# One tile of the next phase ahead of an attention's last but one product with V, and a ring of four PSUM banks for its last transposed scores

## Chip, cores and metric

One NeuronCore of a Trainium2 chip runs the whole program. The metric is the device time of one execution in microseconds. The kernel is written instruction by instruction: every engine has its own list, and semaphores tie the lists together.

## What is computed

The input is X, 4 sequences of 512 tokens with 256 features. Six parts follow each other, each on a layernorm of X and each added to X:

```python
x = x + 0.5 * ffn(layernorm(x))        # 688 hidden, weights from a 16 entry table
x = x + attn0(layernorm(x))            # 16 heads of 16, causal, position bias
x = x + 0.5 * ffn(layernorm(x))
x = x + 0.5 * moe(layernorm(x))        # 16 routed experts (top 4) and 2 shared
x = x + attn1(layernorm(x))            # 16 query heads, 4 key/value heads, rope
x = x + 0.5 * moe(layernorm(x))

p = softmax(mask(q @ k.T * scale + bias)); ctx = p @ v; out = ctx @ Wout
```

Everything is float32. A product is made of three passes over numbers split into a high and a low half (`three_passes`, lines 225 to 229).

## The kernel before

The phases run in the order `ffn0, attn0, ffn1, moe0, attn1, moe1`, behind a stage that builds the weights of the ffn. `attn_phase` serves both attentions. It works in 16 steps y, each for one batch and four heads (`NQ` = 16). A step has these parts:

- "S" (line 1736): plain scores on TensorE, in banks 0 to 3. VectorE takes their row maxima (line 1622).
- "NMT" and "MROW": the maxima are transposed (line 1745), copied by ScalarE (line 1542), and sent by a DMA to a row of `QZ`, so that the second scores come out with the maximum subtracted.
- "ST" (line 1758, with the causal mask by lines 1762 and 1770): transposed scores, keys on the partitions. A step has 11 bankfuls (`NB`), in six groups `GROUPS` of two, the last of one. ScalarE turns each bankful into exponentials in `PT` (line 1551), a ring of 13.
- "PV" (line 1786): 32 small matmuls multiply the step's exponentials with V. It waits for all 11 exponentials.
- "NORM" on VectorE (lines 1634 to 1648): transpose, reciprocal, product, and every second step a transposition back. "CTX": ScalarE's high half `CTXH` (line 1558) and GpSimd's low half `CTXL` (line 1509).
- "OUT" (lines 227 to 229, with `AW` and `CTXH`): the output projection of a batch in two halves. "XADD" (line 1667) adds each to X.

All engines walk one list, `core`, sorted by a hand written slot and rank of each event (`put`). At its end TensorE's order is: ST of step 14 from its second group on, with the transposed maxima of step 15 between, ST of step 15's group 0 (two bankfuls), PV 14, ST of step 15's groups 1 to 5 (nine bankfuls), PV 15, then `block.next.first_pe(pe)` (line 1791), then both halves of OUT of the last batch. There is no S left in this stretch.

`first_pe` is the next phase's function marked `@block.first`. It runs the next phase's first two tiles, which need nothing of this attention's last batch. For the ffn a tile is `up(pe, 0, 4 * occ, m)`: gate and up products, 12 matmuls, in banks m % 2 and 2 + m % 2. For the moe it is `up(pe, b, par, s, k)`: 6 matmuls, in bank 1 + k % 3; the router's 4 matmuls go to bank 0. The two tiles exist only where `occ` is 1: in ffn1, behind attn0, and in moe1, behind attn1. What follows them in the next phase's own list is its third tile (ffn1) or the sum of the router's logits (moe1).

The bank of the transposed scores is given by `st_bank(m)`, m = 11 y + n. Up to m = 157 it alternates between 4 and 5. From `SHARED_FROM` = 158 (the fifth bankful of step 14) it turns through banks 0 to 5, since the plain scores have ended. Banks 6 and 7 serve PV, OUT and the transposed maxima. `st_bank_free` makes TensorE wait for the exponential of the last bankful that was in the bank, or, for a bank not yet used so, for all row maxima (`A["smax"]`).

In moe1 the load of most of the weights (line 606, SP queue) waits for the last PV of attn1.

Of the kernel before, what the change touches and what calls it, by code (L numbers as in the profile page):

```python
# [104 lines left out]
def kernel_program(nc, t, out):  # L105

    with ExitStack() as top:
# [537 lines left out]
        def ffn_phase(phase, occ, WG, WD, PT0, tables, e0, att=None, moe=None):  # L645
# [7 lines left out]
            with ExitStack() as ctx:  # L653
# [35 lines left out]
                @block.sync  # L689
                def _(sp):  # L690
                    if att:
                        memory_free(sp)
                        att.load(sp)
                    if moe:
                        sp.wait_ge(a0["x"], 2 * BATCHES)
                        moe.load_consts(sp)
                        moe.load_tiles(sp, range(MT))
# [9 lines left out]
                def up(pe, u, s, m):  # L707
                    w = FW[m]
                    if m == FT - 1:
                        up_rest(pe, u, s)  # L710
                        return
                    for gu, (done, freed) in enumerate((("gate", "silu"), ("up", "h"))):
                        pe.wait_ge(fs[freed], ring(s, FT, m, 2))
                        if s == 0 and m == 0 and gu == 1:
                            tables.wait_most(pe)
                        if m == 1 and gu == 0:
                            pe.wait_ge(fs["h"], ONE + s * FT)
                        dst = PS[0:w, 2 * gu + m % 2, :]
                        cols = slice(gu * FULL + m * P, gu * FULL + m * P + w)
                        for f in range(DH):  # L720
                            mm = three_passes(pe, dst, WG[:, 0, f, cols], WG[:, 1, f, cols],
                                              XH[:, u, f, :], XL[:, u, f, :], f == 0, f == DH - 1)
                        mm.then_inc(fs[done], 1)
# [1 line left out]
                FIRST = 2 if occ else 0  # L725

                @block.first
                def _(pe):
                    pe.wait_ge(xl_ready, 4 * phase * DH + DH)
                    for m in range(FIRST):  # L730
                        up(pe, 0, 4 * occ, m)

                @block.tensor
                def _(pe):
# [129 lines left out]
        def moe_phase(phase, occ, e0, mw, att=None):  # L864
# [4 lines left out]
            with ExitStack() as ctx:  # L869
# [46 lines left out]
                @block.sync  # L916
                def _(sp):
                    def gate_rows(s, r):
                        n = s * RT + r
                        if r == 0:  # L920
                            sp.wait_ge(ms["gf"], s + 1)
                            sp.dma_start(gates_out[s % 2], GF[GROW:GROW + NR, s % 2, :]).then_inc(ms["gd"], 16)
                            sp.wait_ge(ms["gd"], 16 * (s + 1))
                        if r >= NG or s > 4 * occ:
                            sp.wait_ge(ms["h"], ONE + n - NG + 1)
                        for e_, p0, p1 in pieces(r):
                            sp.dma_start(GB[p0:p1, n % NG, :],
                                         gates_out[s % 2, e_].partition_broadcast(p1 - p0)).then_inc(ms[f"gb{n % NG}"], 16)

                    for b, par, s, e, g in STEPS:  # L930
                        if b == 0 and mw.ready < MT:
                            sp.wait_ge(a1["pv"], BATCHES * QUADS)
                            mw.load_tiles(sp, range(mw.ready, MT))
                        if b == 1 and att:
                            sp.wait_ge(x_updated, x_events(phase))
                            att.load(sp)
                        for r in range(RT):
                            gate_rows(s, r)
                    if phase == len(PHASES) - 1:
                        for b in range(BATCHES):  # L940
                            for jj in range(2):
                                sp.wait_ge(x_updated, ONE + 2 * (e0 + b) + jj + 1)
                                sp.dma_start(out[b].rearrange("(j p) d -> p j d", p=P)[:, 2 * jj:2 * jj + 2, :],
                                             X[:, b * TT + 2 * jj:b * TT + 2 * jj + 2, :]).then_inc(stored, 16)
                        sp.wait_ge(stored, 16 * 2 * BATCHES)
# [207 lines left out]
                FIRST = 2 if occ else 0  # L1153

                @block.first
                def _(pe):
                    b, par, s, e, g = STEPS[0]
                    pe.wait_ge(xl_ready, g * DH + DH)
                    for k in range(FIRST):
                        up(pe, b, par, s, k)  # L1160
                        if k == 0:
                            pe.wait_ge(ms["ct_lo"], occ + 1)
                            router(pe, s, par)

                @block.tensor
                def _(pe):
# [56 lines left out]
        def attn_phase(phase, first_layer, att, PT=None, moe=None):  # L1223
# [12 lines left out]
            with ExitStack() as ctx:  # L1236
# [39 lines left out]
                GROUPS = ((0, 1), (2, 3), (4, 5), (6, 7), (8, 9), (10,))  # L1276


                SHARED_FROM = NB * (NQ - 2) + 4

                def st_bank(m):
                    return 4 + m % 2 if m < SHARED_FROM else (m - SHARED_FROM) % 6

                def st_bank_free(pe, m):
                    before = [n for n in range(max(m - 8, 0), m) if st_bank(n) == st_bank(m)]
# [17 lines left out]
                def maxima(i):  # L1303
                    return sum(READS) * ((i + 1) // NU) + sum(READS[:(i + 1) % NU])
# [366 lines left out]
                def _(pe):  # L1671
# [5 lines left out]
                    for x in core:  # L1677
# [69 lines left out]
                        if x[0] == "ST":  # L1747
                            y, group = x[1:]
                            a, r = divmod(y, QUADS)
                            if group == 0:  # L1750
                                pe.wait_ge(A[f"row{y % 2}"], 16 * (y // 2 + 1))
                            for n in GROUPS[group]:
                                m = NB * y + n
                                st_bank_free(pe, m)
                                for pr, kt, c0, heads in BANKFULS[n]:
                                    z, w = 4 * r + 2 * pr, SEQ - kt * P
                                    dst = PS[:, st_bank(m), c0:c0 + len(heads) * w].rearrange("p (h n) -> p h n", n=w)
                                    pe.matmul(dst, KS[:, kidx(a, z), kt * P:(kt + 1) * P],  # L1758
                                              QZ[:, z + heads[0]:z + heads[-1] + 1, kt * P:SEQ], start=True, stop=False)
                                    if len(heads) == 1:  # L1760
                                        continue
                                    mm = pe.matmul(dst[:, :, 0:P], IDB[:], MTB[:].unsqueeze(1).broadcast_to([P, 2, P]),
                                                   start=False, stop=True)
                                    last = (pr, kt, c0, heads) == BANKFULS[n][-1]
                                    if last:
                                        mm.then_inc(A["st"], 1)
                            for n in GROUPS[group]:
                                for pr, kt, c0, heads in BANKFULS[n]:
                                    if len(heads) == 1:
                                        pe.matmul(PS[:, st_bank(NB * y + n), 0:P], IDB[:], MTB[:], start=False,  # L1770
                                                  stop=True).then_inc(A["st"], 1)
                        if x[0] == "PV":
                            y = x[1]
                            a, r = divmod(y, QUADS)
                            pe.wait_ge(A["exp"], NB * (y + 1))
                            if r == 0:
                                pe.wait_ge(A["v_ready"], NV * (a + 1))
                                pe.wait_ge(A["zero"], 1)
                            bank_free(pe, x)
                            for kt in (0, 1, 3, 2):  # L1780
                                for zi in range(4):
                                    z, pr, h = 4 * r + zi, zi // 2, zi % 2
                                    vh = z if first_layer else (z // 8) * 2 + z % 2
                                    n, c0 = bankful_of(pr, kt, h)
                                    rows = slice(32 * zi, 32 * zi + 32)
                                    mm = pe.matmul(PS[rows, bank(x), kt * P:SEQ], V[:, kt, vh, :],  # L1786
                                                   PT[:, (NB * y + n) % RING, c0:c0 + SEQ - kt * P], start=kt == 0,
                                                   stop=kt == 2, tile_position=(0, rows.start))
                            mm.then_inc(A["pv"], 1)
                        if x == ("PV", NQ - 1):  # L1790
                            block.next.first_pe(pe)
                        if x[0] == "OUT":
                            a, jj = x[1:]
                            if jj == 0:
# [163 lines left out]
```

## Time and profile before

| | us |
|---|---|
| median of 3 runs | 1361.3 |
| range of the runs | 1360.93 to 1363.84 |
| the profiled execution | 1361.17 |
| its span, first to last instruction | 1359.3 |
| TensorE busy in the span | 1278.4 (94%) |
| VectorE busy | 830.9 (61%) |
| ScalarE busy | 616.8 (45%) |
| GpSimd busy | 497.6 (37%) |
| TensorE's mean granted clock | 0.979 of full speed |

The first attention ends near 391 us in the profiled execution, the second near 1043 us. Times in the rows are microseconds from the start of the span. Matmuls are pipelined: the busy times of neighbours overlap, so the spacing of their starts tells what one costs. A wait for several semaphores is put down to the one that came last.

### The profile page before, as it was taken

What the parts mean: (1) busy time and instruction counts of PE and PEld (TensorE: products, weight loads), DVE (VectorE), ACT (ScalarE), POOL (GpSimd) and SP (SyncE); (2) the same over time, 40 slices, a digit from 0 to 9 for tenths busy, and PEclk for the clock granted to TensorE, in tenths of its full rate; (3) what the DMA queues carried; (4) which work ended last, traced back from release to release, by engine and by line L of the source; (5) the groups of instructions that cost most, each with busy time, mean ns of one, the idle gap of its engine ahead of it and who ended that gap; (6) DMA issues with size and microseconds to landing.
All of it is one profiled execution on the core that took longest, in us unless ns stands there. A gap on an engine that the chain in (4) does not pass through costs nothing.

```text
span 1359.3 us, 20721 instructions
## 1 busy us (share of the span) xinstructions
PE 1278.4 (94%) x7216; PEld 974.4 (72%) x7216; DVE 830.9 (61%) x2243; ACT 616.8 (45%) x1119; POOL 497.6 (37%) x480
## 2 busy tenths in 40 slices
PE   6999889999999989999999979999998899999997
PEld 4688656666678868787888866666665778878785
DVE  8856598888647753444544369887873754443422
ACT  3543245546534544443544414444545554444442
POOL 0243523333122424454444453233301444354443
PEclk9999989999999999999999989999999899999999
DMA  7300444333131012332222223111103322222232
GB/s 191 61 1 1 61 59 66 53 66 58 21 133 66 1 54 85 111 99 79 73 82 72 87 60 98 37 36 33 40 14 133 109 81 69 85 66 78 72 99 93
DMA packets 57304, 94.57 MB, mean 70 GB/s; under 512 B 13329, under 2 KB 18321, under 8 KB 57009
## 3 DMA queue, kind: packets, MB, share of 16 engines
q1 hardware_dynamic: 51504, 83.64, 22.1%
q0 software_dynamic: 5120, 9.12, 4.2%
q8 instruction: 57, 0.93, 0.3%
q10 hardware_dynamic: 576, 0.50, 0.2%
q14 instruction: 47, 0.38, 0.1%
HBM read 70.54 MB, written 2.36 MB: 54 GB/s over the span
## 4 chain that ended last, share of the span: by engine, by line
PE 81%; DVE 6%; issue 5%; ACT 3%; POOL 2%; DMA 1%; ACTq 0%; SPq 0%; POOLq 0%; DVEq 0%
PE PS L236 16%; PE PS L227 12%; PE PS L228 11%; PE PS L229 11%; PE PS L237 8%; PE PS L1786 5%; PE PS L1758 5%; PE PS L1736 5%; ACT PT L1551 2%; PE PS L479 2%; DVE PS L1622 2%; POOL HLM L1026 2%; PE PS L201 1%; DVE MASKS L450 1%; PE PS L1770 1%
## 5 line engine op out<-in xcount | busy, mean ns | idle before, releaser
L1026 POOL TENSOR_TENSOR HLM<-HFM,HHM 128x512 fp32r<-128x512 f32 x176 | 233.4, 1329 | 274.9 <-ACT HHM L987 152.6
L1104 DVE TENSOR_TENSOR HFM<-HR,GB 128x512 f32<-128x512 f32 x176 | 146.3, 837 | 301.7 <-POOL HLM L1026 274.8
L236 PE MATMUL PS<-W,HHM 128*128 128x512 f32 (+1 forms) x800 | 296.8, 405 | 10.7 <-POOL HLM L1026 10.0
L1551 ACT ACTIVATE PT<-PS 128x512 f32<-128x512 f32 (+1 forms) x352 | 177.4, 557 | 173.9 <-PE PS L1770 137.1
L1622 DVE CUSTOM_DVE_ANT_0 PS<-PS,MKB 128x128 f32<-128x128 f32 (+3 forms) x512 | 234.1, 522 | 26.1 <-PE PS L1736 26.0
L974 ACT ACTIVATE HR<-PS,B 128x512 f32<-128x512 f32 (+1 forms) x200 | 137.4, 687 | 228.1 <-PE PS L229 225.6
L237 PE MATMUL PS<-W,HLM 128*128 128x256 f32 (+1 forms) x800 | 225.0, 281 | 0.0
L236 PEld LDWEIGHTS PS<-W,HHM 128*128 128x128 f32 (+1 forms) x800 | 151.4, 189 | 57.5 <-POOL HLM L1026 20.3
L227 PE MATMUL PS<-XH,W 128*128 128x512 f32 (+1 forms) x400 | 159.3, 398 | 1.1 <-DVE W L616 0.9
L228 PE MATMUL PS<-XH,W 128*128 128x512 f32 (+1 forms) x400 | 159.1, 398 | 0.0
L229 PE MATMUL PS<-XL,W 128*128 128x512 f32 (+1 forms) x400 | 158.9, 397 | 0.0
L237 PEld LDWEIGHTS PS<-W,HLM 128*128 128x128 f32 (+1 forms) x800 | 152.2, 190 | 5.5
L1736 PE MATMUL PS<-KS,QZ 126*128 126x128 f32 (+3 forms) x512 | 129.2, 368 | 24.4 <-DVE NM L1622 12.0
L1758 PE MATMUL PS<-QZ,KS 128*128 128x512 f32 (+2 forms) x384 | 135.2, 412 | 13.7 <-ACT PT L1551 11.1
L987 ACT ACTIVATE HHM<-HFM 128x512 fp32r<-128x512 f32 x176 | 109.9, 625 | 53.0 <-DVE HFM L1104 50.4
L1736 PEld LDWEIGHTS PS<-KS,QZ 126*128 126x128 f32 x512 | 75.8, 203 | 44.1 <-issue 24.0
L1758 PEld LDWEIGHTS PS<-QZ,KS 128*128 128x128 f32 x384 | 69.1, 192 | 42.9 <-ACT PT L1551 36.5
L227 PEld LDWEIGHTS PS<-XH,W 128*128 128x128 f32 (+1 forms) x400 | 75.3, 188 | 20.9 <-DVE W L616 1.2
L849 POOL TENSOR_TENSOR HL<-HF,HH 128x512 fp32r<-128x512 f32 x40 | 54.0, 1350 | 98.8 <-ACT HH L791 98.6
L229 PEld LDWEIGHTS PS<-XL,W 128*128 128x128 f32 (+1 forms) x400 | 75.3, 188 | 18.4
L228 PEld LDWEIGHTS PS<-XH,W 128*128 128x128 f32 (+1 forms) x400 | 75.4, 188 | 11.0
L1786 PE MATMUL PS<-PT,V 128*32 128x512 f32 (+3 forms) x1024 | 75.5, 436 | 5.2 <-ACT PT L1551 5.2
(157 smaller groups left out, 2123.9 us busy)
## 6 DMA issues: line engine op xcount, KB each, us to landing
GB<-gates SPq DMA_DIRECT2D x64, 256.0 KB, 3.2
RAW<-in_m_w SPq DMA_DIRECT2D x50, 256.0 KB, 5.9
QZ<-QKH SPq DMA_DIRECT2D x124, 64.0 KB, 2.8
GB<-gates SPq DMA_DIRECT2D x32, 224.0 KB, 2.8
GB<-gates SPq DMA_DIRECT2D x32, 192.0 KB, 2.8
KS<-QKH POOLq DMA_DIRECT2D x80, 64.0 KB, 3.8
GB<-gates SPq DMA_DIRECT2D x32, 160.0 KB, 2.5
GB<-gates SPq DMA_DIRECT2D x32, 128.0 KB, 2.9
```

Of the source, the lines that this page charges most:

```text
L227: pe.matmul(psum, w_hi, x_hi, start=start, stop=False)
L228: pe.matmul(psum, w_lo, x_hi, start=False, stop=False)
L229: return pe.matmul(psum, w_hi, x_lo, start=False, stop=stop)
L236: pe.matmul(PS[:, 4 + j, :].rearrange("p (a n) -> p a n", a=2), h_hi[:, tok], w, start=first, stop=False)
L237: mm = pe.matmul(PS[:, 4 + j, 0:D], h_lo[:, tok], w[:, 0, :], start=False, stop=stop)
L1026: pool.tensor_tensor(HL[0:w, k % 2, :], h_tile(k), HH[0:w, k % 3, :].bitcast(F32), ALU.subtract).then_inc(ms["hl"], 1)
L1104: dve.tensor_tensor(HF[:, k % 2, :], HR[:, k % HRN, :], GB[:, n % NG, :], ALU.mult).then_inc(ms["h"], 1)
L1551: act.activation(PT[:, m % RING, 0:w], PS[:, st_bank(m), 0:w], ACT.Exp, scale=0.25).then_inc(A["exp"], 1)
L1622: dve.tensor_tensor_reduce(out=src, in0=src, in1=MKB[:, SEQ - n:], scale=-1.0, scalar=-2.0 * PAD, op0=ALU.add, op1=ALU.min, accum_out=NM[: ...
L1736: mm = pe.matmul(PS[:, b0 + h, c0:c0 + n], QZ[0:MAXROW, z, qt * P:(qt + 1) * P], KS[0:MAXROW, kidx(a, z), 0:n], start=True, stop=True)
L1758: pe.matmul(dst, KS[:, kidx(a, z), kt * P:(kt + 1) * P], QZ[:, z + heads[0]:z + heads[-1] + 1, kt * P:SEQ], start=True, stop=False)
L1786: mm = pe.matmul(PS[rows, bank(x), kt * P:SEQ], V[:, kt, vh, :], PT[:, (NB * y + n) % RING, c0:c0 + SEQ - kt * P], start=kt == 0, stop=kt ...
```

## The change

The next phase's first two tiles are handed over one at a time. The first now stands in TensorE's list ahead of PV 14 (behind the first two bankfuls of step 15), the second where both stood, behind PV 15. In moe1 the router's matmuls, which stood between the two tiles, follow the second. Ahead of the moved tile TensorE waits for all row maxima, since they were taken in the banks that it writes.

The moved tile holds its banks until the next phase reads them: banks 0 and 2 for the ffn (`first_layer`), bank 1 for the moe. The second moe tile has bank 2, the router bank 0. So the last transposed scores, from m = 158 on, turn through four banks: 1, 3, 4, 5 in the first attention and 0, 3, 4, 5 in the second. Nothing is computed that was not computed before, and no DMA is moved.

```diff
                 @block.first
-                def _(pe):
+                def _(pe, m):
                     pe.wait_ge(xl_ready, 4 * phase * DH + DH)
-                    for m in range(FIRST):
-                        up(pe, 0, 4 * occ, m)
+                    up(pe, 0, 4 * occ, m)
...
                 @block.first
-                def _(pe):
+                def _(pe, k):
                     b, par, s, e, g = STEPS[0]
                     pe.wait_ge(xl_ready, g * DH + DH)
-                    for k in range(FIRST):
-                        up(pe, b, par, s, k)
-                        if k == 0:
-                            pe.wait_ge(ms["ct_lo"], occ + 1)
-                            router(pe, s, par)
+                    up(pe, b, par, s, k)
+                    if k == FIRST - 1:
+                        pe.wait_ge(ms["ct_lo"], occ + 1)
+                        router(pe, s, par)
...
                 SHARED_FROM = NB * (NQ - 2) + 4
+                TAIL_BANKS = (1, 3, 4, 5) if first_layer else (0, 3, 4, 5)
 
                 def st_bank(m):
-                    return 4 + m % 2 if m < SHARED_FROM else (m - SHARED_FROM) % 6
+                    return 4 + m % 2 if m < SHARED_FROM else TAIL_BANKS[(m - SHARED_FROM) % 4]
...
+                        if x == ("PV", NQ - 2):
+                            pe.wait_ge(A["smax"], maxima(LAST_UNIT - 1))
+                            block.next.first_pe(pe, 0)
                         if x[0] == "PV":
...
                         if x == ("PV", NQ - 1):
-                            block.next.first_pe(pe)
+                            block.next.first_pe(pe, 1)
```

## Rows read from the trace of the kernel before

**Rows 1.** The page: the span, and the chain that ended last.

```profile
span 1359.3 us, 20721 instructions
...
PE 81%; DVE 6%; issue 5%; ACT 3%; POOL 2%; DMA 1%; ACTq 0%; SPq 0%; POOLq 0%; DVEq 0%
```

**Rows 2.** Busy time by stretch: us, PE, PEld, DVE, ACT, POOL busy (xcount), granted clock, DMA.

```profile
372.00:383.00 11.00, 8.41 (x89) 4.20 (x88) 1.53 (x4) 6.26 (x14) 0.40 (x1) 1.00 0.01 1
...
1025.00:1036.00 11.00, 8.40 (x89) 4.24 (x87) 1.73 (x4) 6.07 (x14) 0.22 (x1) 1.00 0.00 0
```

**Rows 3.** Timeline of TensorE, first attention's tail: start, us, what [idle before <-releaser].

```profile
371.51 0.73 PE L1758 MATMUL PS<-QZ,KS 128*128 128x512 f32 x2 [0.42 <-DMA QZ<-MROW]
...
373.27 2.36 PE L1786 MATMUL PS<-PT,V 128*32 128x512 f32 x32 [0.90 <-ACT PT L1551]
375.57 0.62 PE L1758 MATMUL PS<-QZ,KS 128*128 128x384 f32 x2
...
380.44 2.36 PE L1786 MATMUL PS<-PT,V 128*32 128x512 f32 x32 [1.69 <-ACT PT L1551]
382.73 0.50 PE L227 MATMUL PS<-XH,WGU 128*128 128x512 f32 x1
...
388.41 0.28 PE L227 MATMUL PS<-AW,CTXH 128*128 128x256 f32 x1
```

**Rows 4.** Timeline of ScalarE there; the third row is from a narrower stretch.

```profile
369.49 1.05 ACT L1551 ACTIVATE PT<-PS 128x512 f32<-128x512 f32 x2
...
370.96 3.22 ACT L1551 ACTIVATE PT<-PS 128x384 f32<-128x384 f32 x7
...
371.70 1.05 ACT L1551 ACTIVATE PT<-PS 128x512 f32<-128x512 f32 x2
...
376.30 4.09 ACT L1551 ACTIVATE PT<-PS 128x384 f32<-128x384 f32 x9 [2.12 <-PE PS L1770]
```

**Rows 5.** Timelines of VectorE, GpSimd and TensorE behind the last product.

```profile
382.87 0.72 DVE L1634 STREAM_TRANSPOSE TP<-PS 128x512 f32<-128x512 f32 x1 [5.70 <-PE PS L1786]
...
385.82 1.29 POOL L1509 TENSOR_TENSOR CTXL<-TP,CTXH 128x512 fp32r<-128x512 f32 x1 [13.42 <-ACT CTXH L1558]
...
394.94 0.47 PE L236 MATMUL PS<-WD,HH 128*128 128x512 f32 x1 [0.48 <-issue]
```

**Rows 6.** Timeline of TensorE, second attention's tail.

```profile
1024.30 0.73 PE L1758 MATMUL PS<-QZ,KS 128*128 128x512 f32 x2 [0.39 <-DMA QZ<-MROW]
...
1026.08 2.36 PE L1786 MATMUL PS<-PT,V 128*32 128x512 f32 x32 [0.93 <-ACT PT L1551]
...
1033.24 2.36 PE L1786 MATMUL PS<-PT,V 128*32 128x512 f32 x32 [1.67 <-ACT PT L1551]
1035.53 0.50 PE L227 MATMUL PS<-XH,W 128*128 128x512 f32 x1
...
1037.03 0.39 PE L1130 MATMUL PS<-XH,CT 128*32 128x512 f32 x1
...
1039.96 0.38 PE L227 MATMUL PS<-AW,CTXH 128*128 128x256 f32 x1 [0.46 <-POOL CTXL L1509]
...
1044.70 1.03 PE L1139 MATMUL PS<-PAIR,HFM 32*128 32x16 f32 x8 [1.61 <-DVE PAIR L1041]
```

**Rows 7.** Timeline of ScalarE there; the first row is from a narrower stretch.

```profile
1024.51 1.04 ACT L1551 ACTIVATE PT<-PS 128x512 f32<-128x512 f32 x2
...
1029.10 4.09 ACT L1551 ACTIVATE PT<-PS 128x384 f32<-128x384 f32 x9 [2.12 <-PE PS L1770]
```

**Rows 8.** Timeline of GpSimd there.

```profile
1038.62 1.29 POOL L1509 TENSOR_TENSOR CTXL<-TP,CTXH 128x512 fp32r<-128x512 f32 x1 [13.41 <-ACT CTXH L1558]
```

**Rows 9.** Timeline of TensorE in the moe phase behind it.

```profile
1062.94 0.79 PE L236 MATMUL PS<-W,HHM 128*128 128x512 f32 x1 [3.81 <-POOL HLM L1026]
...
1068.09 0.40 PE L236 MATMUL PS<-W,HHM 128*128 128x512 f32 x1
...
1070.88 0.40 PE L236 MATMUL PS<-W,HHM 128*128 128x512 f32 x1
```

## The prediction

> **What bounds the kernel now.** The page comes first: TensorE holds 81% of the chain that ended last [rows 1], so a microsecond of TensorE idleness matters only where nothing else is late behind it. The table by stretch comes next. In the last 11 us of each attention TensorE is busy 8.4 of 11 us and ScalarE 6.1 to 6.3 [rows 2]: neither is full, so they wait for each other in turn, and the order of the work decides.
>
> The timelines show that order. In the first attention's tail TensorE writes the first two transposed scores of step 15 at 371.51, idles 0.90 us, runs product 14 at 373.27 (2.36 us), then the other nine scores from 375.57, idles 1.69 us, and runs product 15 at 380.44 [rows 3]. On ScalarE the exponentials stop after a row of seven that ends at 374.18, stand still 2.12 us, and resume at 376.30 with nine in a row of 4.09 us, which end at 380.39; product 15 starts 0.05 us later [rows 4, 3]. So those nine exponentials set product 15, and they begin only when TensorE has left product 14. Product 14 is on the path, and **whatever stands ahead of it is too**, beyond the 0.90 us in which it waits for ScalarE.
>
> Behind product 15 runs a second chain: VectorE's transposition at 382.87, and so on to GpSimd's low half, which ends at 385.82 + 1.29 = 387.11 [rows 5]. The output projection needs it, and starts at 388.41, because TensorE is busy with two tiles of the next phase from 382.73 to then [rows 3]. So here that chain has 1.25 us to spare (388.41 - 387.11, less 0.05 for a signal). The second attention has the same picture (products at 1026.08 and 1033.24, nine exponentials from 1029.10, idle 0.93 and 1.67 us) [rows 6, 7], but the next tiles are half as long: the low half ends at 1039.91 [rows 8], the projection starts at 1039.96 after an idle 0.46 us [rows 6], and the chain has nothing to spare.
>
> **What the change is worth at most.** If product 15 weren't delayed at all, the projection could start 1.25 us earlier in the first attention and not at all earlier in the second. That is the ceiling: 1.25 us, 0.09%.
>
> **The four banks.** A bank now comes round after four scores instead of six. The score that stands last before the inserted tile (step 15, second) takes the bank of step 14's ninth, whose exponential starts at 371.70; two of that width take 1.05 us there, spaced 0.48, so one ends at 371.70 + 0.57 = 372.27, and 372.32 with a signal [rows 4]. Its score now starts at about 371.84: the pair that starts at 371.51 takes 0.73, the last of them 0.40 [rows 3]. So it slips 0.48 us. In the second attention the same exponential ends at 1024.51 + 0.57 = 1025.08 and the score starts at 1024.30 + 0.33 = 1024.63 [rows 6, 7]: 1025.13 - 1024.63 = 0.50 us. The banks before it also wait (the ninth score for the exponential of the fifth, which ends at 369.49 + 0.57 = 370.06 [rows 4]), but these waits end before this one and aren't added. Queued behind the score are the inserted tile, product 14 and the nine scores, so the 0.5 us goes on. Ends: 0, if the slip stays inside the idle 0.90; and 1.0, if ScalarE starved for one score as well. I take 0.5, since the wait is read from a row. In the nine later exponentials I charge nothing: a bank's turn is one exponential (0.57), a signal (0.05), a score (0.33) and its mask (0.28), 1.23 us, against four exponentials of 0.45 (4.09 / 9), 1.8 us [rows 3, 4]; if that cover went, each lap would cost the difference.
>
> The Trainium skill, Perfetto Trace Analysis, section Matmul Optimizations, says that all eight PSUM banks should be in use, for parallelism. By that, narrowing the ring is a loss, and the rows just read agree, with 0.48 us of waiting in one place; the two banks taken are still in use, by the tile. Without a bank wait the sum below would be 1.0 us lower.
>
> **The tile ahead of product 14, first attention.** 12 matmuls and no DMA are moved. 24 of them took 388.41 - 382.73 = 5.68 us, so 12 take 2.84 [rows 3]. The pair of scores ends at 373.27 - 0.90 = 372.37; plus 0.48, plus 2.84, is 375.69, less some 0.05 for the overlap of neighbours. Product 14 starts at 375.64, not 373.27: **2.4 us late**. The nine scores, the nine exponentials (ScalarE now stands still 4.5 us, not 2.12) and product 15 start 2.4 us late. The new wait for the maxima asks for the count that the scores in shared banks asked for ten scores before, so it is met. Behind product 15 only one tile is left: TensorE is done at 382.73 + 2.4 + 2.84 = 387.97, and the low half ends at 387.11 + 2.4 = 389.5. The projection starts at 389.56 instead of 388.41: **+1.15 us**, with TensorE idle some 1.6 us ahead of it. What follows hangs on the projection (both additions to X, then VectorE's first product, its two halves and the first down product, at 394.94 [rows 5]) in the same order, so the 1.15 us stays. The spare 1.25 us absorbed the rest.
>
> **The same in the second attention.** Here the tile is 6 matmuls, 1037.03 - 1035.53 = 1.50 us; the router's 4 stay behind product 15, now after the second tile [rows 6]. The pair of scores ends at 1026.08 - 0.93 = 1025.15; plus 0.50 and 1.50, less 0.05, is 1027.10: product 14 is 1.0 us late, product 15 too. TensorE's three pieces behind it become two, 2.4 us (1035.53 + 1.0 + 2.4 = 1038.95), while the low half ends at 1040.91: the projection starts **1.0 us late**, at 1040.96. The logits' copy on ScalarE moves with the router, and has room: their sum on TensorE waits until 1044.70 for VectorE, behind the additions to X [rows 6]. The weight DMAs on the SP queue wait for product 15 and start 1.0 us late as well, with their users.
>
> **Sum:** 1.15 + 1.0 = +2.15 us. The profiled run took 1361.17 us with a span of 1359.3, and lies 0.1 us under the median of the three, so both serve: 1361.17 + 2.15 = **1363.3 us**, 0.15% slower. A measurement of this kernel can tell about 0.2%, 2.7 us: faster is under 1358.6, slower over 1364.0. Without bank waits it is 0.65 + 0.5 = 1.15 us, 1362.3; with twice the bank waits 1364.3.
>
> **Rivals.**
> 1. *The tile fills idle time.* It stands ahead of two waits of TensorE, 0.90 and 0.93 us. If idle time were what counts, both would be won: 1361.17 - 1.83 = 1359.3. For it: TensorE's share of the chain. Against it: product 14's followers wait on ScalarE, not on TensorE's total. The Trainium skill, Perfetto Trace Analysis, section Optimization Strategies, says to keep the matmul engine as highly used as possible; the idle times of rows 3 and 6 would have it fill them with this tile, and the same section sends one to the engine that holds it up, here ScalarE's exponentials.
> 2. *The clock falls as well (slower).* After an idle 3.81 us TensorE ran at its lower level, 1.2 GHz: four down pairs and six up matmuls took 1068.09 - 1062.94 = 5.15 us, against 1070.88 - 1068.09 = 2.79 at 2.4 GHz, 2.35 us lost [rows 9]. The change lengthens or adds an idle time ahead of each projection to 1.6 to 2.0 us. One fall in either tail gives 1363.3 + 2.35 = 1365.7. Against it: the idle 1.69 and 1.67 us of today, each followed by a product, end at full speed (granted clock 1.00 in both stretches [rows 2]). It decides if an idle time of the new length costs the clock as the one of 3.81 us did.
> 3. *Nothing moves.* If the four banks cost nothing and the tile fits where TensorE waits anyway, because the exponentials really start from something else, it stays within 0.3 us: 1361.2. Against it: the 2.12 us halt ends on TensorE's score, in both tails.
>
> **How the numbers follow.** The forecast's mechanism has 0.75: its own range is 1362.3 to 1364.3. Rival 1 has 0.08, rival 2 has 0.09, rival 3 has 0.08. Two in ten may fall outside, so the range runs from 1360.8 (rival 3 and the slow end of rival 1, where part of the gain is kept) to 1365.5 (nearly all of rival 2). Slower by over 0.2% holds the forecast's upper end (0.18) and rival 2: 0.27. Faster by over 0.2% lies past rival 1 and past the ceiling: 0.03. The rest, 0.70, is the same.
>
> **What would show it.** In the new profile: product 14 some 2.4 and 1.0 us later against the scores before it; ScalarE's halt ahead of the nine exponentials 4.5 and 3.1 us long instead of 2.12; the nine still in a row of 4.09; product 15 right behind them; an idle time of 1.6 to 2.0 us ahead of both projections, ended by GpSimd's low half; a wait of some 0.5 us for an exponential among step 14's last scores. Wrong would be: a short halt (then the tile ran elsewhere), the nine exponentials spread by waits for TensorE (then the ring is too small, and it is slower than I say), or a projection that TensorE still reaches last.

## The result, and the profile after

| | before | after |
|---|---|---|
| median | 1361.35 us (18 runs) | 1364.09 us (18 runs) |
| range | 1359.9 to 1364.15 | 1362.15 to 1368.74 |
| ratio, 95% interval | | 1.0026 [1.0017, 1.0035] |
| profiled run | 1361.17 us | 1362.83 us |

The change made the kernel slower: 2.7 us by the medians, 3.5 us by the ratio. The forecast was 1363.3 us, 2.15 us slower. Three slow executions of kernels below (1759, 1826 and 3087 us) are left out of every ratio and median.

The page's head says that the amount of work is the same (7216 matmuls), and the span longer than the 1359.3 us before:

```profile
span 1361.0 us, 20722 instructions
...
PE 1281.3 (94%) x7216; PEld 978.0 (72%) x7216; DVE 827.8 (61%) x2243; ACT 616.9 (45%) x1119; POOL 499.9 (37%) x480
```

The timeline of TensorE in the first attention's tail, which answers to [rows 3] (L1789 is the product with V here, as L1786 was):

```profile
371.84 0.84 PE L1758 MATMUL PS<-QZ,KS 128*128 128x512 f32 x2
...
372.61 0.47 PE L227 MATMUL PS<-XH,WGU 128*128 128x512 f32 x1
...
375.57 2.36 PE L1789 MATMUL PS<-PT,V 128*32 128x512 f32 x32
377.86 0.62 PE L1758 MATMUL PS<-QZ,KS 128*128 128x384 f32 x2
...
382.73 2.36 PE L1789 MATMUL PS<-PT,V 128*32 128x512 f32 x32 [1.10 <-ACT PT L1551]
385.02 0.50 PE L227 MATMUL PS<-XH,WGU 128*128 128x512 f32 x1
...
389.43 0.38 PE L227 MATMUL PS<-AW,CTXH 128*128 128x256 f32 x1 [1.37 <-POOL CTXL L1509]
```

The tile (372.61) now stands in front of product 14, which no longer waits for ScalarE. The nine scores, product 15 and the projection follow it. The projection, once reached by TensorE last, now waits 1.37 us for GpSimd's low half. ScalarE there, which answers to [rows 4]:

```profile
370.81 3.22 ACT L1551 ACTIVATE PT<-PS 128x384 f32<-128x384 f32 x7
378.59 4.09 ACT L1551 ACTIVATE PT<-PS 128x384 f32<-128x384 f32 x9 [4.56 <-PE PS L1770]
```

Its halt grew from 2.12 to 4.56 us, and the nine exponentials still take 4.09 us. GpSimd's low half, as in [rows 5]:

```profile
388.11 1.26 POOL L1509 TENSOR_TENSOR CTXL<-TP,CTXH 128x512 fp32r<-128x512 f32 x1 [15.85 <-ACT CTXH L1558]
```

TensorE in the second attention's tail, as in [rows 6]:

```profile
1024.58 0.48 PE L227 MATMUL PS<-XH,W 128*128 128x512 f32 x1
...
1026.14 2.36 PE L1789 MATMUL PS<-PT,V 128*32 128x512 f32 x32
...
1033.30 2.36 PE L1789 MATMUL PS<-PT,V 128*32 128x512 f32 x32 [1.09 <-ACT PT L1551]
...
1040.00 0.39 PE L227 MATMUL PS<-AW,CTXH 128*128 128x256 f32 x1 [1.82 <-POOL CTXL L1509]
...
1044.74 1.03 PE L1138 MATMUL PS<-PAIR,HFM 32*128 32x16 f32 x8 [1.61 <-DVE PAIR L1040]
...
1051.52 0.40 PE L236 MATMUL PS<-W,HHM 128*128 128x512 f32 x1
```

and ScalarE there, as in [rows 7]:

```profile
1029.16 4.09 ACT L1551 ACTIVATE PT<-PS 128x384 f32<-128x384 f32 x9 [3.17 <-PE PS L1770]
```

The two traces are shifted against each other by what happened between the attentions (product 13 starts at 1018.04 before and 1017.06 after), so distances are compared, from the start of product 13 (the product with V of step 13) to that of the projection:

| us | first attention | second attention |
|---|---|---|
| before | 388.41 - 365.24 = 23.17 | 1039.96 - 1018.04 = 21.92 |
| after | 389.43 - 365.08 = 24.35 | 1040.00 - 1017.06 = 22.94 |
| difference | +1.18 | +1.02 |

That is +2.20 us, where 1.15 + 1.0 was forecast. A second effect stands behind the second projection. From its start to the first down product of the moe phase (an expert's second product, line 236) it was 1050.05 - 1039.96 = 10.09 us before, and is 1051.52 - 1040.00 = 11.52 us after. The table by stretch shows why: the granted clock (the first number behind POOL's, 1.00 being 2.4 GHz) is below 1 for some of it, so TensorE fell to 1.2 GHz there.

```profile
1044.00:1047.00 3.00, 2.26 (x12) 1.89 (x13) 1.28 (x10) 0.80 (x2) 0.00 (x0) 0.85 1.05 397
1047.00:1050.00 3.00, 3.00 (x9) 2.22 (x9) 2.50 (x17) 1.20 (x2) 0.41 (x1) 0.58 0.81 299
```

In the same stretches of its profiled run the kernel before had 1.00, and TensorE did more there:

```profile
1044.00:1047.00 3.00, 2.30 (x14) 1.95 (x15) 1.28 (x11) 0.80 (x2) 0.00 (x0) 1.00 1.04 397
1047.00:1050.00 3.00, 3.00 (x14) 2.16 (x12) 2.78 (x13) 2.41 (x4) 1.29 (x1) 1.00 0.83 303
```

So in this pair of traces the order accounts for 2.20 us and the fall for 11.52 - 10.09 = 1.43 us. The profiled runs are only 1.7 us apart because the stretch between the two attentions happened to take 2.0 us less after (1017.06 - 389.43 = 627.63 us, against 1018.04 - 388.41 = 629.63).

Two theories had to be told apart. **Order theory**: the time is that of what stands ahead of product 14 and behind product 15. **Clock theory**: the new idle time also costs clock. The older rivals, that the ring of four banks is the cost and that the tile fills idle time, were tried with them.

### The profile page after: what moved, and what is told of

It is laid out like the page before. It is cut to its first block, busy times and chain, and to the rows that moved or that the text cites. A ratio compares the mean times of both kernels' runs of the same rounds, so it can differ in the third digit from the quotient of the medians.

```text
span 1361.0 us, 20722 instructions
## 1 busy us (share of the span) xinstructions
PE 1281.3 (94%) x7216; PEld 978.0 (72%) x7216; DVE 827.8 (61%) x2243; ACT 616.9 (45%) x1119; POOL 499.9 (37%) x480
## 4 chain that ended last, share of the span: by engine, by line
PE 80%; DVE 7%; issue 5%; ACT 3%; POOL 2%; DMA 1%; ACTq 0%; SPq 0%; POOLq 0%; DVEq 0%
PE PS L236 16%; PE PS L227 12%; PE PS L228 11%; PE PS L229 11%; PE PS L237 8%; PE PS L1789 5%; PE PS L1758 5%; PE PS L1736 5%; ACT PT L1551 2%; DVE PS L1622 2%; DVE MASKS L450 2%; POOL HLM L1025 2%; PE PS L479 2%; PE PS L201 1%; PE PS L1762 1%
## 5 line engine op out<-in xcount | busy, mean ns | idle before, releaser
L1509 POOL TENSOR_TENSOR CTXL<-TP,CTXH 128x512 fp32r<-128x512 f32 x16 | 20.4, 1276 | 165.1 <-ACT CTXH L1558 157.0
```

## The experiments

Edits are against the changed kernel or the kernel before, as said. Each run was compared with the kernel before on the same chip.

**The ring of four alone.** The changed kernel, with the tile back behind product 15:

```diff
-                        if x == ("PV", NQ - 2):
-                            pe.wait_ge(A["smax"], maxima(LAST_UNIT - 1))
-                            block.next.first_pe(pe, 0)
...
                         if x == ("PV", NQ - 1):
+                            block.next.first_pe(pe, 0)
                             block.next.first_pe(pe, 1)
```

> The ring of four banks alone, with both tiles behind product 15 as before. Order theory (only what stands ahead of product 14 for longer than its own wait for ScalarE counts): the two first scores of step 15 slip by 0.4 to 0.5 us, which ends inside TensorE's 0.90 us wait ahead of product 14, so product 14, the nine exponentials and the projections stay where they were: 0.0 us, 1361.3. Bank theory (the smaller ring itself is the cost): 0.5 us and more in each tail, 1362.3 or over, with the nine exponentials spread beyond 4.09 us.

Measured: ratio 1.0004 [0.9991, 1.0017]. TensorE, then ScalarE, in the first tail:

```profile
373.04 2.36 PE L1786 MATMUL PS<-PT,V 128*32 128x512 f32 x32 [0.32 <-ACT PT L1551]
...
380.20 2.36 PE L1786 MATMUL PS<-PT,V 128*32 128x512 f32 x32 [1.10 <-ACT PT L1551]
```

```profile
376.06 4.09 ACT L1551 ACTIVATE PT<-PS 128x384 f32<-128x384 f32 x9 [2.12 <-PE PS L1770]
```

Product 14's wait shrank from 0.90 to 0.32 us (0.93 to 0.33 in the second attention), so the ring's 0.6 us was spent inside it. The distances from product 13 to the projection are those of the kernel before: 388.18 - 365.00 = 23.18 us, and 21.90 in the second attention. So by the traces the ring costs nothing by itself; the ratio alone, whose interval reaches 1.0017, couldn't say so. What the ring costs with the tile behind it follows from the doubled tile below.

**One attention at a time.** In the first of these two kernels only the first attention has the change, in the second only the second attention; the other keeps six banks and both tiles behind product 15:

```diff
-                TAIL_BANKS = (1, 3, 4, 5) if first_layer else (0, 3, 4, 5)
+                TAIL_BANKS = (1, 3, 4, 5) if first_layer else (0, 1, 2, 3, 4, 5)
...
-                        if x == ("PV", NQ - 2):
+                        if x == ("PV", NQ - 2) and first_layer:
...
-                            block.next.first_pe(pe, 1)
+                            for k in (1,) if first_layer else (0, 1):
+                                block.next.first_pe(pe, k)
```

> The change in the first attention alone; the second keeps six banks and both tiles behind its product 15. Order theory: product 14 of the first attention 2.4 us late, its projection 1.15 us late, 1362.5. Clock theory (a good part of the measured loss comes from TensorE falling to 1.2 GHz behind the second attention, where the new idle time is longest): nothing of that here, so also 1362.5, with a spread of the runs as small as that of the kernel before (within 1360 to 1365).

> The change in the second attention alone; the first is as before. Order theory: product 14 of the second attention and its projection 1.0 us late, 1362.3. Clock theory: the same 1.0 us, and in many runs a fall to 1.2 GHz at about 4 to 10 us behind the projection's start, worth some 1.4 us more as in the profile of the changed kernel: 1363 to 1364, with single runs above 1366.

Measured: the first alone 1.0003 [0.9992, 1.0014], the second alone 1.0008 [0.9997, 1.0020]. Distances with the first alone: 389.77 - 365.43 = 24.34 us and 21.91 us (+1.17, 0.0); with the second alone 23.20 and 1041.37 - 1018.41 = 22.96 us (0.0, +1.04). Order theory's parts are there and independent. The ratios can't tell +1.2 us from none. For the clock, the first expectation failed: with the second attention untouched, its trace showed a fall behind it too (11.55 us from the projection to the first down product). The second alone showed two; TensorE behind the projection, and the table by stretch:

```profile
1041.37 0.39 PE L227 MATMUL PS<-AW,CTXH 128*128 128x256 f32 x1 [1.82 <-POOL CTXL L1509]
...
1047.59 1.03 PE L1138 MATMUL PS<-PAIR,HFM 32*128 32x16 f32 x8 [1.60 <-DVE PAIR L1040]
...
1054.37 0.40 PE L236 MATMUL PS<-W,HHM 128*128 128x512 f32 x1
```

```profile
1041.00:1044.00 3.00, 2.63 (x16) 2.63 (x17) 0.54 (x1) 1.31 (x2) 0.32 (x1) 0.75 0.97 311
1044.00:1047.00 3.00, 1.98 (x10) 1.69 (x8) 1.10 (x4) 0.00 (x0) 0.00 (x0) 0.68 1.05 387
1047.00:1050.00 3.00, 2.41 (x13) 2.05 (x14) 1.28 (x12) 0.80 (x2) 0.00 (x0) 0.88 1.06 402
1050.00:1053.00 3.00, 3.00 (x9) 2.22 (x9) 2.73 (x15) 1.21 (x2) 0.87 (x1) 0.55 0.28 102
```

One fall begins some 1.1 us behind the projection's start, so behind the idle 1.82 us, and slows the projection itself; one lies behind the 1.60 us. The first down product starts 13.00 us behind the projection's start.

**The tile twice.** The changed kernel with the tile's matmuls issued twice ahead of product 14 (the first set is overwritten, so this is added work). Shown is the ffn's tile, behind the first attention; the moe's got the same:

```diff
                     pe.wait_ge(xl_ready, 4 * phase * DH + DH)
+                    if m == 0:
+                        for gu in range(2):
+                            cols = slice(gu * FULL, gu * FULL + P)
+                            for f in range(DH):
+                                three_passes(pe, PS[:, 2 * gu, :], WG[:, 0, f, cols], WG[:, 1, f, cols],
+                                             XH[:, 0, f, :], XL[:, 0, f, :], f == 0, f == DH - 1)
                     up(pe, 0, 4 * occ, m)
```

> The changed kernel, with the matmuls of the tile ahead of product 14 issued twice in both attentions (the first set is overwritten, so this is added work). Order theory: every microsecond ahead of product 14 now lands on the end: 2.84 + 1.50 = 4.3 us more than the changed kernel, 1361.3 + 2.15 + 4.3 = 1367.8. Theory that the tile fills idle time: part of the added time vanishes in waits, under 2 us more than the changed kernel, 1365.5 or less.

Measured: 1.0047 [1.0028, 1.0065], 1368.4 us, 4.3 us over the changed kernel's 1364.09 by the medians (on different chips, and 6 runs), 2.9 us by the ratios. The trace is sharper. In the first tail (L1801 is the product here):

```profile
378.41 2.36 PE L1801 MATMUL PS<-PT,V 128*32 128x512 f32 x32
...
392.27 0.38 PE L227 MATMUL PS<-AW,CTXH 128*128 128x256 f32 x1 [1.36 <-POOL CTXL L1521]
```

The distance grew by 27.14 - 24.35 = 2.79 us there and by 1.42 in the second attention: all of the 4.3 us expected but 0.1. The theory that a tile fills idle time falls.

This also gives the ring's part in the change. One tile takes 2.79 us, product 14 had 0.90 us of waiting to give, and it came 10.49 - 8.03 = 2.46 us late: 2.46 - 2.79 + 0.90 = 0.57 us are left for the ring. In the second attention it is 1.04 - 1.42 + 0.93 = 0.55 us. So the ring that cost nothing alone costs its whole 0.6 us once a tile has used up the wait that hid it.

**The tile one product later.** The changed kernel with the tile ahead of product 15, where TensorE waited 1.69 us before the change:

```diff
-                        if x == ("PV", NQ - 2):
+                        if x == ("PV", NQ - 1):
                             pe.wait_ge(A["smax"], maxima(LAST_UNIT - 1))
                             block.next.first_pe(pe, 0)
```

> The changed kernel with the tile moved down by one product: ahead of product 15 in place of product 14, the ring of four banks kept. Order theory: product 14 and the nine exponentials as before the change. In the first attention the 2.84 us tile stands in front of a wait of 1.10 us, so product 15 is 1.7 us late, its projection 388.41 + 0.5 (low half 387.11 + 1.7 = 388.8 plus a signal): +0.45 us. In the second the 1.50 us tile stands in front of 1.10 us: +0.4 us. Sum +0.85 us, 1362.2. Rival (any tile ahead of a product costs the whole of its excess over the wait, and nothing is spared behind it): +1.7 + 0.4 = +2.1 us, 1363.5.

Measured: 1.0004 [0.9992, 1.0015].

```profile
372.91 2.36 PE L1789 MATMUL PS<-PT,V 128*32 128x512 f32 x32 [0.32 <-ACT PT L1551]
...
381.68 2.36 PE L1789 MATMUL PS<-PT,V 128*32 128x512 f32 x32
...
388.38 0.39 PE L227 MATMUL PS<-AW,CTXH 128*128 128x256 f32 x1 [1.35 <-POOL CTXL L1509]
```

From product 14 to 15 it is 8.77 us, 1.6 more than the 7.17 before, but the projection follows 6.70 us behind product 15, not 7.97: the distance is +0.35 us, and +0.21 in the second attention, 0.56 in all where 0.85 was expected. In the first attention the 1.27 us by which TensorE reached the projection later than the low half did absorbs the rest, as it does in the changed kernel. In both attentions together the same tile costs 1.6 us less here than one product earlier.

**The new idle time filled.** The changed kernel with unused matmuls where TensorE waits for the low half:

```diff
                         if x == ("PV", NQ - 1):
                             block.next.first_pe(pe, 1)
+                            for k in range(5 if first_layer else 7):
+                                pe.matmul(PS[:, 5, :], W[:, 0, 0:P], XH[:, 0, 0, :], start=True, stop=True)
```

> The changed kernel, with matmuls into a bank that is free then (5 in the first attention, 7 in the second; their result is not used) behind the second tile, where TensorE would wait for GpSimd's low half (1.37 and 1.82 us in the changed kernel). They take 5 and 7 times 0.233 us, less than the wait. Order theory: the projections start at the same distance from product 15 (6.7 us) and the time is that of the changed kernel, 1363.5. Clock theory: the idle stretch is what makes TensorE fall to 1.2 GHz behind the second attention; with it filled, no fall in the 12 us behind the projection's start, and 1 to 1.5 us less than the changed kernel in the median, 1362.3, with no run above 1366.

It ran twice; the second time beside the changed kernel itself on one chip:

> The changed kernel itself, beside the next three on one chip. By its order of work it is 2.2 us over the kernel before (in its trace from product 13 to the projection: +1.18 us in the first attention, +1.02 in the second), ratio 1.0016. Clock theory: 0.5 to 1.5 us on top of that, ratio 1.002 to 1.0027, since TensorE falls to 1.2 GHz behind the second attention in more of its runs; then also over the next kernel by that much.

> The changed kernel with TensorE's new idle time ahead of both projections filled by unused matmuls, beside the changed kernel on the same chip. Order theory: equal to the changed kernel within 0.3 us. Clock theory: 0.5 to 1.5 us faster than it, near ratio 1.0016 to the kernel before or under it.

Measured: filled 1.0008 [0.9998, 1.0018] and 1.0001 [0.9989, 1.0013]; the changed kernel again 1.0022 [1.0010, 1.0033]. On the same chip the medians are 1362.18 filled and 1364.39 unfilled. The distances to the projection are the same (24.39 and 22.99 us, filled). The first fill's trace:

```profile
1042.79 0.39 PE L227 MATMUL PS<-AW,CTXH 128*128 128x256 f32 x1 [0.22 <-POOL CTXL L1509]
...
1047.54 1.03 PE L1138 MATMUL PS<-PAIR,HFM 32*128 32x16 f32 x8 [1.61 <-DVE PAIR L1040]
...
1052.88 0.47 PE L236 MATMUL PS<-W,HHM 128*128 128x512 f32 x1
```

The down product stands 10.09 us behind the projection's start, and 10.07 in the second trace, against 11.51 in the changed kernel's second trace. So work that nobody uses makes the changed kernel faster: clock theory holds. The medians differ by 2.2 us, more than the 0.5 to 1.5 expected; in this pair of traces it is one fall, 1.4 us.

**Filling on the kernel before.** One unused matmul ahead of the second attention's projection, six ahead of the sum of the router's logits:

```diff
                             block.next.first_pe(pe)
+                            if not first_layer:
+                                pe.matmul(PS[:, 5, :], W[:, 0, 0:P], XH[:, 0, 0, :], start=True, stop=True)
...
                             if k == 1 and b == 0:
+                                for q in range(6 if occ else 0):
+                                    pe.matmul(PS[:, 5, :], W[:, mw.slot(0), 0, 0:P], XH[:, par, 0, :], start=True, stop=True)
                                 router_sum(pe, s)
```

> The kernel before with unused matmuls in its two idle times behind the second attention: one of 0.23 us ahead of the projection (idle 0.46 us there) and six of 0.23 us ahead of the sum of the router's logits (idle 1.61 us). They end before what TensorE waits for. Order theory: 0.0 us. Clock theory: the falls to 1.2 GHz seen there in some runs of the kernel before as well (5 to 10 us behind the projection's start) go, 0.3 to 1 us faster in the median.

Measured: 0.9986 [0.9978, 0.9995], faster than the kernel before by 1.4 us in the medians and 1.9 by the ratio, where 0.3 to 1 was expected.

```profile
1038.44 0.39 PE L227 MATMUL PS<-AW,CTXH 128*128 128x256 f32 x1 [0.22 <-POOL CTXL L1511]
...
1043.17 1.03 PE L1139 MATMUL PS<-PAIR,HFM 32*128 32x16 f32 x8 [0.22 <-DVE PAIR L1041]
...
1048.51 0.47 PE L236 MATMUL PS<-W,HHM 128*128 128x512 f32 x1
```

No fall, 10.07 us. With all traces side by side, from the second projection's start to the first down product:

| second attention's tail | traces | us |
|---|---|---|
| idle filled | 3 | 10.07 to 10.09, no fall |
| unfilled, idle 0.43 to 0.46 us ahead of the projection, as before the change | 6 | once 10.09 (the kernel before), five times 11.49 to 11.55 |
| unfilled, idle 1.82 or 1.83 us ahead of the projection | 5 | three times 11.51 or 11.52, twice 12.94 and 13.00 |

One fall costs 1.4 us, two cost 2.9. This time isn't won back later: from the first down product to the end of the span it is 308.8 to 309.9 us in all fourteen traces, and the four without a fall lie in the same band (309.25 to 309.9). A fall behind the second attention is the usual case with the idle times of before the change as well; the trace of the kernel before was the one of six without it, and its gain from the filling suggests that its other runs have such falls. Both traces with a second fall have the longer idle time ahead of the projection. They are two of five against none of six, and from two other kernels (the second alone, and the tile one product later), so that the change adds a second fall is likely, not shown.

**Scores ahead of product 14.** On the kernel before, one more group of step 15's scores stands ahead of product 14:

```diff
-                    put(NU * y + n + LAG, 4 if n < NU else 0, "ST", y, n)
+                    put(NU * y + n + LAG - (y == NQ - 1 and n == 1), 4 if n < NU else 0, "ST", y, n)
```

> The kernel before, with the third and fourth transposed scores of step 15 (one group) ahead of product 14 in place of behind it. Order theory: they fit in TensorE's 0.90 us wait, and the exponentials then resume as soon as product 14 has freed its slots, some 0.05 us behind its end instead of 0.67: product 15 and the projection 0.6 us earlier in both attentions, -1.2 us, 1360.1. Rival (the exponentials are bound by the slots or by ScalarE itself, not by the score's place): 0.0, 1361.3.

Measured: 0.9991 [0.9980, 1.0001]. TensorE and ScalarE, first tail:

```profile
373.34 2.36 PE L1786 MATMUL PS<-PT,V 128*32 128x512 f32 x32 [0.38 <-ACT PT L1551]
...
379.97 2.36 PE L1786 MATMUL PS<-PT,V 128*32 128x512 f32 x32 [1.69 <-ACT PT L1551]
```

```profile
375.82 4.09 ACT L1551 ACTIVATE PT<-PS 128x384 f32<-128x384 f32 x9 [1.59 <-PE PS L1786]
```

Here the 0.90 us idle is filled with work that ScalarE needs next. Its halt is 1.59 us and ends on product 14 itself. The distances fell by 0.54 and 0.53 us; the ratio's interval just includes no gain.

**Half a tile ahead of product 15,** in the first attention, with all else in the order of the kernel before, except that the router follows the second moe tile as in the change. `up` got an argument for which half to issue; the ring there has banks 1 to 5:

```diff
+                        if x == ("PV", NQ - 1) and first_layer:
+                            pe.wait_ge(A["smax"], maxima(LAST_UNIT - 1))
+                            block.next.first_pe(pe, 0, (0,))
...
+                        if x == ("PV", NQ - 1) and first_layer:
+                            block.next.first_pe(pe, 0, (1,))
+                            block.next.first_pe(pe, 1, (0, 1))
```

> The kernel before, with one half of the first tile (6 matmuls, one bank) ahead of product 15 of the first attention only, and a ring of five banks there; the second attention as before. Order theory: 1.42 us of matmuls fit in TensorE's 1.69 us wait (1.1 to 1.7 left by the smaller ring), product 15 is at most 0.3 us late, and TensorE reaches the projection 1.4 us earlier, where now the low half decides: 387.16 to 387.5 in place of 388.41, -0.9 to -1.25 us, 1360.2. Rival (the projection hangs on the low half already, or later work doesn't follow it): 0.0, 1361.3.

Measured: 0.9991 [0.9981, 1.0002].

```profile
380.59 2.36 PE L1791 MATMUL PS<-PT,V 128*32 128x512 f32 x32
...
387.32 0.38 PE L227 MATMUL PS<-AW,CTXH 128*128 128x256 f32 x1
```

Product 15 is on time (7.16 us behind product 14) and the distance is 21.93 us, 1.24 less than before. That is the ceiling that the prediction worked out, 1.25 us. By the first down product of the ffn 1.14 us of it are left (393.95 - 365.39 = 28.56 us from product 13, against 394.94 - 365.24 = 29.70). The ratio's interval includes no gain here too.

**Both together:**

> Both edits that worked, on the kernel before: one half of the first tile ahead of product 15 of the first attention, and the second group of step 15's scores ahead of product 14 in both. Order theory: the gains add up, since one shortens the way to product 15 and the other what TensorE owes behind it: 1.24 + 0.54 + 0.53 = 2.3 us, ratio 0.9983, 1359.1. Rival (in the first attention they share one idle time of TensorE, so the half tile now delays product 15): the first attention gains 1.2 us and not 1.8, 1.7 us in all, 1359.7.

Measured: 0.9985 [0.9973, 0.9997]. The distances are 386.66 - 365.23 = 21.43 us (-1.74) and 21.39 us (-0.53), 2.27 us less in all: the gains add up. This is the only one of the three whose ratio is clear of 1; that it is faster than the other two is shown by the distances, not by the ratios. It wasn't tried together with filled idle time.

## Why the prediction was right or wrong

- **What bounds the tails**: right. The exponentials resume 0.7 us behind product 14's end in every kernel where the scores follow it; the doubled tile carried 4.2 of 4.3 us to the projections. So rival 1, that the tile fills idle time, falls, and rival 3, that nothing moves, falls with product 14's delay.
- **The ceiling of 1.25 us**: right, 1.24 in the half tile's trace.
- **The four banks**: right, and a little small. The wait was worked out as 0.48 and 0.50 us; it is 0.57 and 0.55 with the tile behind it. That the nine exponentials wouldn't suffer was right: 4.09 us again. The Trainium skill's rule to use all eight banks (Perfetto Trace Analysis, Matmul Optimizations) agrees with this wait, but the ring of four alone moved no projection (23.18 us against 23.17).
- **The tile ahead of product 14**: product 14 was forecast 2.4 and 1.0 us late. From product 13 it is 10.49 us in place of 8.03, and 9.08 in place of 8.04: 2.46 and 1.04.
- **The projections**: +1.15 and +1.0 were forecast, +1.18 and +1.02 came. The idle time ahead of them is 1.37 and 1.82 us (1.6 and 2.0 were forecast). "Stays" was a little short in the first attention: by the first down product (396.04 - 365.08 = 30.96 us from product 13, against 29.70) the +1.18 is +1.26 us. The prediction's 1038.95 should read 1038.93, and nothing hangs on it.
- **The clock**: wrong. The prediction held the fall for a rival of 0.09, "one fall in either tail", because the idle 1.69 and 1.67 us of today end at full speed. That reading was of one run, and of the wrong place: the fall comes behind the second projection, where an idle 1.61 us stood in [rows 6] all along. By the table above one fall is the usual case there, and with the new idle ahead of the projection two traces of five have a second one. It should have been a term of the sum. As an estimate from these few traces: one fall more in 2 of 5 runs and one more where, before the change, one trace in six had none, 1.4 x (0.4 + 0.17) = 0.8 us. With 2.2 us for the order that makes 3.0, ratio 1.0022, inside both intervals of the change. The price, 2.35 us, was read from another fall, with more work under it; here it is 1.4.
- **The number**: 1363.3 against 1364.09, within the range. But the likeliest outcome, within 0.2%, was missed: 1.0026 is past it, though its interval reaches from 1.0017. The order alone, 2.2 us or 1.0016, lies just under that interval; the term that was left out and that the traces show is the clock. That it is small enough to leave the number in the range is luck.

What stays open: how often a second fall comes in the changed kernel itself, whose two traces have one each. Seven falls in the five traces with the long idle time would make 1.4 x 1.4 = 2.0 us on the average, as an estimate, which is near the 2.2 us between the medians of filled and unfilled; one fall alone would leave 0.8 us to chance. Each run left one trace, and between the two tails, where all kernels do the same work, the time from the first projection to the second attention's product 13 varied from 626.6 to 631.4 us, so that medians alone don't settle a microsecond.

## What to carry to other kernels

An idle gap of the busiest engine is worth filling with work that the engine it waits for needs next, or with independent work that fits into it. The same 0.9 us gap gave 0.5 us when filled with the next scores, and cost 1.0 and 1.2 us when an independent tile longer than the gap was put there, with a smaller ring. Half a tile in the 1.69 us gap delayed nothing and gave 1.24 us. Look as well at what else the gap hides: the ring's 0.6 us of waiting was free until the gap was gone. Before moving work, follow the chain behind the place that it leaves, since what it covered there (1.25 us in one attention, nothing in the other) is the most that can be won. And read the clock of more than one run before calling an idle time harmless.

## What was not expected of the hardware

- Unused matmuls made kernels faster. Seven in front of the projection and five in the other attention: 1.0022 [1.0010, 1.0033] to 1.0001 [0.9989, 1.0013] on one chip. One and six on the kernel before: 0.9986 [0.9978, 0.9995].
- TensorE fell to 1.2 GHz in a stretch whose longest idle time is 1.6 or 1.8 us: in ten of eleven traces with an idle 0.43 to 1.83 us ahead of the projection and 1.60 or 1.61 us behind it, and in none of three with 0.22 us ahead of it (in two of these the second idle time was still there).
- The number of falls differs between traces that do the same work in the same order behind the second attention's product 15: none in the kernel before, one in the kernel with the scores moved ahead of product 14; one in each of the changed kernel's two traces, two with the second attention alone changed. Whether it also differs between runs of one program isn't shown.
